# Layer-norm roots by Newton steps on GpSimd, and expert outputs summed feature-major, in a two-layer transformer kernel

## The diff under test

The norm's statistics end with a guess of the inverse root, made of the bits of variance plus epsilon (a shift, then a product with -1 and a constant), on VectorE. GpSimd takes three Newton steps on it (before: ScalarE's root of the reciprocal and one Newton step). The roots on ScalarE are gone, in both layers.

The expert down products of layer 0 are now one 128x512 product for each chunk, summed feature-major, and placed between the later chunks. The sum of the residual and the norm that they are added to is made feature-major too, by GpSimd, from the copies that ScalarE made (`featT`, `xnT`); it waits for the turned norm. The result goes straight into layer 1's condition; it is turned to tokens later, for layer 1's residual.

```diff
-            def down0(b, bk, *tiles):
-                pe.wait_ge(S["hid_ready"], C0 * (b + 1))
-                for t in tiles:
-                    for c in range(C0):
-                        r = mm(ps[:, bk, tile(t)], hid[:, c, tile(t)], vu[:, c, :], start=(c == 0), stop=(c == C0 - 1))
-                if t == NT - 1:
+            def down0(b, bk, *chunks):
+                for c in chunks:
+                    pe.wait_ge(S["hid_ready"], C0 * b + c + 1)
+                    r = mm(bank(bk), vu[:, c, :], hid[:, c, :], start=(c == 0), stop=(c == C0 - 1))
+                if c == C0 - 1:
                     r.then_inc(S["down_ps"], 1)
...
             for c in range(5, C0):
                 up0(0, c)
                 select0(0, c)
-            down0(0, 6, 0, 1, 2)
+                down0(0, 6, 2 * c - 10, 2 * c - 9)
+            down0(0, 6, 6)
             turn_norm(1, 5, 0)
-            down0(0, 6, 3)
+            down0(0, 6, 7)
             hash_mm(1, 4)
+            condition_in(0, 0, 0)
+            similarity(1, 5)
+            for c in range(1, HC):
+                condition_in(0, c, c)
             turn_x3(0, 7)
-            similarity(1, 5)
-            for c in range(HC):
-                condition_in(0, c, c)
+            condition_out(0, 6)
             turn_weights(1, 4)
-            condition_out(0, 6)
+            pe.wait_ge(S["x3_ready"], 1)
             project1(0, 1, 3, 7)
...
             for c in range(2, C0):
                 up0(1, c)
                 select0(1, c)
-            for t in range(NT):
-                down0(1, 4, t)
-                if t == 1:
-                    landmark_scores(0)
-                for u in ((), (0, 1, 2), (3, 4, 5), (6, 7))[t]:
-                    maxima(0, u)
-            turn_x3(1, 3)
+                if c >= 6:
+                    down0(1, 4, c - 6)
+            down0(1, 4, 2, 3, 4)
+            pe.wait_ge(S["silu_ready"], B * C0)
+            landmark_scores(0)
+            for u in range(3):
+                maxima(0, u)
+            down0(1, 4, 5, 6)
+            for u in range(3, 6):
+                maxima(0, u)
+            down0(1, 4, 7)
+            maxima(0, 6)
+            maxima(0, 7)
...
             condition_out(1, 4)
+            turn_x3(1, 3)
             maxima(1, 5)
             maxima(1, 6)
+            pe.wait_ge(S["x3_ready"], 2)
             project1(1, 2, 3, 4)
...
                 step(v.tensor_scalar(veps[:, b, :], mv[:, b, :, 1], EPS, None, ALU.add))
-                v.reciprocal(rinv[:, b, :], veps[:, b, :]).then_inc(S["mv_ready"], 1)
+                bits = root[:, b, :].bitcast(I32)
+                step(v.tensor_scalar(bits, veps[:, b, :].bitcast(I32), 1, None, ALU.arith_shift_right))
+                v.tensor_scalar(bits, bits, -1, ROOT_BITS, ALU.mult, ALU.add).then_inc(S["mv_ready"], 1)
...
-            def norm_root(b, layer):
-                act.wait_ge(S["mv_ready"], B * layer + b + 1)
-                f(root[:, b, :], rinv[:, b, :], ACT.Sqrt).then_inc(S["rstd_ready"], 1)
...
             def add_norm(b):
-                pool.wait_ge(S["n0_ready"], b + 1)
-                g_.tensor_tensor(base[:, b], x1[:, b], x2[:, b], ALU.add).then_inc(S["x12_ready"], 1)
+                pool.wait_ge(S["xn0_ready"], b + 1)
+                g_.tensor_tensor(featT[:, b, :], featT[:, b, :], xnT[:, b, :], ALU.add).then_inc(S["x12_ready"], 1)
                 pool.wait_ge(S["x12_ready"], b + 1)
+            def norm_newton(b, layer):
+                pool.wait_ge(S["mv_ready"], B * layer + b + 1)
+                for last in (False, False, True):
+                    step(g_.tensor_tensor(rinv[:, b, :], root[:, b, :], root[:, b, :], ALU.mult))
+                    step(g_.tensor_tensor(rinv[:, b, :], rinv[:, b, :], veps[:, b, :], ALU.mult))
+                    step(g_.tensor_scalar(rinv[:, b, :], rinv[:, b, :], -0.5, 1.5, ALU.mult, ALU.add))
+                    r = g_.tensor_tensor((rstd if last else root)[:, b, :], rinv[:, b, :], root[:, b, :], ALU.mult)
+                    if layer == 1 or not last:
+                        step(r)
+                if layer == 1:
+                    step(g_.tensor_scalar(totr[:, b, :], mv[:, b, :, 0], -1.0, None, ALU.mult))
+                    r = g_.tensor_tensor(rinv[:, b, :], totr[:, b, :], rstd[:, b, :], ALU.mult)
+                r.then_inc(S["rstd_ready"], 1)
...
                 if g == 6:
+                    norm_newton(0, 0)
                     add_norm(0)
             add_bias(1)
+            norm_newton(1, 0)
             add_norm(1)
```

More of the change, by code:

```diff
@@ L60 @@
 TURN_STEPS = 6
+ROOT_STEPS = 11
+roots_before = lambda n: min(max(n - 6, 0), B)
 SPLIT_STEPS = 3
+ROOT_BITS = 0x5F3759DF
 WINDOW = 2 * PARTS - 1
@@ L75 @@
 xn0_ps xn0_ready xn1_ps xn1_ready
-hash_ps hash_ready sim_ps cwp_ready cwT_ps cwT_ready up_proj_ps silu_ready sel_ps hid_ready down_ps x3_ready x12_ready
-x3T_ps x3T_ready h1_ps h1_ready y1_ps y1_ready
+hash_ps hash_ready sim_ps cwp_ready cwT_ps cwT_ready up_proj_ps silu_ready sel_ps hid_ready down_ps x3T_ready x12_ready
+x3_ps x3_ready h1_ps h1_ready y1_ps y1_ready
 l1q_ps l1k_ps l1v_ps l1q_ready l1k_ready bl1_ready lm_ready v1_ready l1_parts
@@ L390, in wait_row_part @@
                 if i < 2:
-                    sp.wait_ge(S["pool_step"], TURN_STEPS + SPLIT_STEPS * n + (1, 3)[i])
+                    sp.wait_ge(S["pool_step"], TURN_STEPS + SPLIT_STEPS * n + ROOT_STEPS * roots_before(n) + (1, 3)[i])
                 else:
@@ L717, in select0 @@
                     mm(bank(2 + n % 2), sel0[:, c, :], cwT[:, b, :], start=True, stop=True).then_inc(S["sel_ps"], 1)
-            def down0(b, bk, *tiles):
-                pe.wait_ge(S["hid_ready"], C0 * (b + 1))
-                for t in tiles:
-                    for c in range(C0):
-                        r = mm(ps[:, bk, tile(t)], hid[:, c, tile(t)], vu[:, c, :], start=(c == 0), stop=(c == C0 - 1))
-                if t == NT - 1:
+            def down0(b, bk, *chunks):
[3 more added lines that the diff above has]
+                if c == C0 - 1:
                     r.then_inc(S["down_ps"], 1)
             def turn_x3(b, bk):
-                pe.wait_ge(S["x3_ready"], b + 1)
-                turn(bk, x3[:, b], S["x3T_ps"])
+                pe.wait_ge(S["x3T_ready"], b + 1)
+                for t in range(NT):
+                    r = nc.tensor.transpose(ps[:, bk, tile(t)], featT[:, b, tile(t)], ident[:])
+                r.then_inc(S["x3_ps"], 1)
             def condition_in(b, c, bk):
@@ L1258, in norm_gain, with norm_scale @@
                 step(r)
-            def norm_newton(b, layer):
+            def norm_scale(b, layer, rows):
                 dve.wait_ge(S["rstd_ready"], B * layer + b + 1)
[L1262 to L1267, removed]
                 for t in range(NT):
@@ L1323, in experts_out @@
                 dve.wait_ge(S["down_ps"], b + 1)
-                v.scalar_tensor_tensor(out=x3[:, b].rearrange("p n f -> p (n f)"), in0=bank(bk), scalar=scale[:, 0:1],
-                                       in1=base[:, b].rearrange("p n f -> p (n f)"), op0=ALU.mult,
-                                       op1=ALU.add).then_inc(S["x3_ready"], 1)
+                v.scalar_tensor_tensor(out=featT[:, b, :], in0=bank(bk), scalar=scale[:, 0:1], in1=featT[:, b, :],
+                                       op0=ALU.mult, op1=ALU.add).then_inc(S["x3T_ready"], 1)
             def conditioned(b, bk):
@@ L1371, in _ @@
                     norm_gain(0, 0, rows0)
-                if (g, u) == (5, 13):
-                    norm_newton(0, 0)
                 if (g, u) == (5, 14):
@@ L1437, in _ @@
             norm_gain(1, 0, rows0)
-            norm_newton(1, 0)
             norm_scale(1, 0, rows0)
@@ L1515, in add_x3 @@
                 dve.wait_ge(S["xo_ready"], NG * (b + 1))
+                dve.wait_ge(S["x3_ready"], b + 1)
                 v.tensor_tensor(x4[:, b], O[:, b], x3[:, b], ALU.add).then_inc(S["x4_ready"], 1)
@@ L1744, in normalise @@
             def normalise(b):
-                act.wait_ge(S["rstd_ready"], B + 2 * b + 2)
+                act.wait_ge(S["rstd_ready"], B + b + 1)
                 for t in range(NT):
@@ L1773, in copy_x3 @@
             def copy_x3(b, bk):
-                act.wait_ge(S["x3T_ps"], b + 1)
-                f(featT[:, b, :], bank(bk), ACT.Copy).then_inc(S["x3T_ready"], 1)
+                act.wait_ge(S["x3_ps"], b + 1)
+                f(x3[:, b].rearrange("p n f -> p (n f)"), bank(bk), ACT.Copy).then_inc(S["x3_ready"], 1)
             def gelu_hidden(b, *banks):
@@ L1827, in _ @@
                     adapter_relu(0, 7, 0, P, bdn)
-                if (g, u) == (5, 9):
-                    norm_root(0, 0)
                 if (g, u) == (6, 11):
@@ L1843, in _ @@
             silu(0, 4, 5, 6, 7)
-            norm_root(1, 0)
             copy_norm(1, 5)
             copy_hash(1, 4)
-            copy_x3(0, 7)
             key_exp(1)
             gelu_hidden(0, 0, 1, 2, 3)
+            copy_x3(0, 7)
```

(9 more changed lines are left out.)

## The program it belongs to

```python
# adapter with norm (layer 0; layer 1 is alike, with the root as a division)
y = hidden + jnp.einsum('bsk,bkh->bsh', z, Wu) + bu
mu = jnp.mean(y, axis=-1, keepdims=True)
var = jnp.mean(jnp.square(y - mu), axis=-1, keepdims=True)
return (y - mu) * jax.lax.rsqrt(var + EPS) * g + b
...
# experts of layer 0: top 4 of 32 keys, width 32 each
for k in range(TOP_K):
    ik = idx[..., k]
    vd = values_down[ik]
    vu = values_up[ik]
    proj = jax.nn.silu(jnp.einsum('btd,btdp->btp', x, vd))
    o = jnp.einsum('btp,btpd->btd', proj, vu)
    out = out + o * w[..., k:k + 1]
return x + out * scale
```

## Baseline

| What | Value |
|---|---|
| median of 3 runs (lowest to highest) | 455.49 us (455.07 to 457.54) |
| the profiled execution: its time, its span | 454.47 us, 452.7 us |
| TensorE matmul busy | 417.4 us (92%) |
| VectorE, ScalarE, GpSimd busy | 278.8 us (62%), 246.1 us (54%), 130.4 us (29%) |
| granted TensorE clock, mean | 0.969 |
| clock in tenths, slices 11 and 12 of 40 (113 to 136 us) | 6 and 7 |
| chain that ended last, by engine | PE 65%, DVE 10%, SPq 7%, ACT 7%, issue 5%, DMA 4% |
| copy of batch 0's turned norm on ScalarE (line 1737) | 134.81 to 135.41 us |
| next score matmuls on the chain, from the last group's first on | 139.19 us |
| first score of layer 1's landmarks on the chain (line 761) | 205.29 us |

### Profiler output for the unedited kernel

How to read it: one execution, slowest core, us unless ns; L and a number is a source line. 1 busy time by engine, 2 the same in 40 slices (tenths; PEclk the granted TensorE clock), 3 DMA queues, 4 the chain that set the end, 5 groups by cost and what they waited for, 6 DMA issues and landing times.

```text
span 452.7 us, 7892 instructions
## 1 busy us (share of the span) xinstructions
PE 417.4 (92%) x2739; PEld 249.9 (55%) x2739; DVE 278.8 (62%) x653; ACT 246.1 (54%) x478; POOL 130.4 (29%) x173
## 2 busy tenths in 40 slices
PE   8989998999898889889898988999999999889997
PEld 5454222243122356337454545999789977783443
DVE  2878987877824264376489882466156635664564
ACT  1526666766667654462667655553465354752641
POOL 7472401111110001000183421466146624631100
PEclk9979999999679999999989999999999999999999
DMA  6572558000002000067136403000000000000000
GB/s 171 169 181 83 124 139 180 16 3 1 2 3 64 1 1 2 1 181 170 29 119 152 117 4 81 1 1 0 3 1 1 1 1 1 1 2 0 0 25 23
DMA packets 29501, 23.27 MB, mean 51 GB/s; under 512 B 14622, under 2 KB 26422, under 8 KB 29462
## 3 DMA queue, kind: packets, MB, share of 16 engines
q1 hardware_dynamic: 29462, 22.77, 19.7%
HBM read 17.29 MB, written 5.24 MB: 50 GB/s over the span
## 4 chain that ended last, share of the span: by engine, by line
PE 65%; DVE 10%; SPq 7%; ACT 7%; issue 5%; DMA 4%; POOL 0%; ACTq 0%; DVEq 0%; POOLq 0%
PE ps L1062 9%; PE ps L1053 8%; PE ps L588 5%; PE ps L578 4%; PE ps L556 3%; SPq L324 3%; SPq L369 3%; PE ps L723 2%; PE ps L1003 2%; DMA KS<-parts_layer 2%; PE ps L1032 2%; PE ps L903 2%; PE ps L1011 2%; PE ps L969 2%; PE ps L613 2%
## 5 line engine op out<-in xcount | busy, mean ns | idle before, releaser
L1815 ACT ACTIVATE PT<-ps 128x512 f32<-128x512 f32 x128 | 70.4, 600 | 37.9 <-PE ps L578 37.4
L1202 DVE TENSOR_REDUCE negm<-ps 128x1 f32<-128x512 f32 x112 | 71.5, 683 | 18.7 <-PE ps L556 18.4
L2146 POOL TENSOR_TENSOR late<-late 128x544 f32<-128x544 f32 (+3 forms) x48 | 44.1, 929 | 58.2 <-ACT late L1949 58.1
L1053 PE MATMUL ps<-late 128*128 128x136 f32 x384 | 53.0, 281 | 0.9 <-DVE late L1601 0.8
L1949 ACT ACTIVATE late<-ps 128x544 f32<-128x544 f32 (+1 forms) x60 | 31.5, 533 | 40.8 <-PE ps L1053 40.2
L578 PE MATMUL ps<-QS,KS 75*128 75x512 bf16 x128 | 49.7, 402 | 4.4 <-DMA QS<-negT 2.6
L1053 PEld LDWEIGHTS ps<-late 128*128 128x128 f32 x384 | 48.4, 190 | 3.6 <-DVE late L1601 3.2
L556 PE MATMUL ps<-KS,QS 72*128 72x512 bf16 x112 | 45.1, 410 | 0.4 <-DVE negm L1202 0.2
L1588 DVE SCALAR_TENSOR_TENSOR late<-ps,late 128x544 f32<-128x544 f32 (+3 forms) x48 | 24.1, 515 | 32.7 <-ACT late L1949 32.5
L1062 PE MATMUL ps<-late 128*128 128x136 f32 (+1 forms) x288 | 39.7, 281 | 1.0 <-DVE late L1588 1.0
L1062 PEld LDWEIGHTS ps<-late 128*128 128x128 f32 x288 | 38.4, 196 | 2.9 <-DVE late L1588 1.2
(11 more groups left out here) (284 smaller groups left out, 750.5 us busy)
## 6 DMA issues: line engine op xcount, KB each, us to landing
QS<-parts_layer SPq DMA_DIRECT2D x24, 120.0 KB
KS<-parts_layer SPq DMA_DIRECT2D x24, 120.0 KB
QS<-parts_layer SPq DMA_DIRECT2D x24, 96.0 KB
KS<-parts_layer SPq DMA_DIRECT2D x24, 96.0 KB
parts_layer<-early SPq DMA_DIRECT2D x16, 128.0 KB, 1.8
parts_layer<-QS SPq DMA_DIRECT2D x8, 160.0 KB, 1.8
parts_layer<-early SPq DMA_DIRECT2D x8, 160.0 KB, 1.9
xT<-in_xT SPq DMA_DIRECT2D x2, 256.0 KB, 3.0
```

The source lines that it names most:

```text
L1053: r = mm(head_ps(l, j, 0, WA), Wl[l][:, j, 0:P], Wl[l][:, j, :], start=True, stop=True)
L1202: v.tensor_reduce(negm[:, g % 2, u:u + 1], bank(m % 3), AX.X, ALU.max, negate=True).then_inc(S["smax_done"], 1)
L1815: f(PT[:, k % 2 * 4 + n % GH, :], bank(3 + n % 3), ACT.Exp, scale=MAPS).then_inc(S["exp_done"], 1)
L2146: g_.tensor_tensor(Fl[l][:, lo:hi, at:WA], Wl[l][:, lo:hi, at:WA], W2l[l][:, lo:hi, at:WA], ALU.subtract).then_inc(S["f_ready"], (hi - lo) ...
```

## A guess before measuring

It took TensorE to bound most of the four places changed. It gave its terms' sum as -5.4 us, kept 1.7 us back for new gaps, and predicted 451.8 us, 8 in 10 between 446.0 and 458.5 us.

## Measured

Change in run time: +1.3%.

The change made the kernel slower. Its undisturbed runs stand at 1.0131 of those of the kernel before, 95% interval [1.0106, 1.0156] (medians 459.74 us and 455.46 us, 22 runs each); 1.3% is 6.0 us. The profiled execution took 460.34 us, its span is 458.4 us.

What follows compares the result with a forecast made beforehand.

Steps and rivals of the forecast that it cites:

- -7: Attention of layer 0: 7 us gained, about 2 us from the table-load gap and 5 us from the slow clock stretch.
- +1.6: Last attention group of layer 0: GpSimd's add before the split of the maxima delays the scores, 1.6 us lost.
- -0.3: Expert stage: norm's turn 4.3 us later, later orders give back 2.1 us (batch 0) and 2.5 us (batch 1); 0.3 us gained.
- +0.5: Layer 1, inverse iterations: extra GpSimd steps, partly paid by table loads gone, 0.5 us lost.
- +0.8: Layer 1, tail: extra GpSimd steps, partly paid by table loads gone, 0.8 us lost.
- Attention, the step that failed: Layer 0's attention: without ScalarE's root, the table-load gap (about 2 us) and slow scores behind it (5 us) go.
- Order of the experts' work: Expert stage: five down products ahead of the last chunks start batch 1's statistics 3.7 us later, its turn 4.3 us later.
- The way to slower: TensorE's new waits before last attention group and norm's turn each bring low clock, 4 us each: 459 us; slower, chance 0.22.
- Batch 1's condition: After the expert stage, batch 1: later orders give back 2.5 us.
- Newton steps: GpSimd, 0.28 us a step: about 3 us in batch 1's expert-stage norm; layer 1, eight more steps per batch, 2.2 us.
- The wait before the last attention group: Layer 0's attention: add, split and store end near 140.8 us, scores had started at 139.2 us; 1.6 us lost.

## Afterwards

### Why the prediction was wrong

The measured 459.74 us lies outside the range of 446.0 to 458.5 us, and on the other side of the 455.5 us before. Two parts of the change made the loss: the order of TensorE's work in the expert stage, with batch 0's down products ahead of the last chunks (the early order; behind the chunk loop is the later order), and the Newton steps on GpSimd. The feature-major sum by itself did not. By the ratios to the kernel before, with the down products behind the chunk loop and the old roots the kernel took 0.9969 [0.9935, 1.0002]; with the roots moved to GpSimd as well 1.0062 [1.0017, 1.0108]; and with the down products ahead of the last chunks too, the change as it stands, 1.0131 [1.0106, 1.0156]. The steps are +0.9% for the roots and +0.7% for the order; the second is uncertain in size, since the intervals touch.

By another path the raw ratios give other sizes: the early order with the old roots took 1.0161 [1.0080, 1.0242], more than with both parts, and the roots moved alone 1.0131 [1.0052, 1.0211], four runs each. Much of the difference came with the clock, whose mean was 0.962 in the first of these two and 0.972 in the full change. An estimate that takes it out is a straight line through the runs compared (one slope, 2.9 us for each 0.01 of clock, and an own level for each kernel). Taken at one clock, the early order costs 3.4 us with the new roots and 4.3 us with the old; the new roots cost 3.4 us in the later order, 2.5 us in the early one and 4.3 us with the old expert code; the feature-major sum without either wins 2.4 us. Each of these is good to 1 to 1.5 us.

The prediction's own sum is also wrong: its five terms (-7, +1.6, -0.3, +0.5, +0.8) make -4.4 us, and not the -5.4 us that it went on with, so by its own terms it should have said 452.8 us.

- **Attention, the step that failed.** The prediction booked 7 us: 2 us for the gap at ScalarE's table loads and 5 us for the low clock behind it, which it took to follow from the gap. The gap follows from the loads; the low clock need not. In two kernels with the loads put back, TensorE waited 1.23 and 1.24 us, as before the change (1.24 us), and kept the full clock behind it (in the first 1.00 from 113 to 136 us, against 0.70 in the trace that the prediction was made from). The five traces without the loads have no low clock there, so that the loads make it more likely is not excluded; but with only the roots moved, the mean clock over the runs was 0.975, as in the kernel before (0.975). What the missing loads gain from the norm's statistics to the last group's maxima is 0.6 us (12.06 against 12.64 us at full clock). The price of the low clock was right for that one execution (4.8 us); it was taken for a cost of the code. The kernel's own runs, from 449 to 460 us, show how much executions vary.
- **Order of the experts' work: the mechanism was right, its gain was not.** The prediction said that batch 1's norm would be turned 4.3 us later, since the down products hold up the last chunk's gate; by the traces it is 4.4 us later, counted from the first weighted chunk of the expert stage, with a wait of 5.10 us. That the figure fits is in part luck. Four products stand ahead of the last chunk and not five, so the statistics start 3.4 us later and not 3.7 us; from there to the scaling it is 1.9 us longer (5.4 against 3.5 us) and not 1 us; and in the kernel before the norm was ready 0.9 us ahead of its turn. The prediction then booked 2.1 us given back before layer 1's first projection, and there the delay had grown to 5.7 us (37.9 against 32.2 us): behind the wait TensorE ran at 0.51 of full speed from 174 to 181 us, which is nearly all at the lower of its two levels. With only the down products moved behind the chunk loop, the wait fell to 1.64 us, the clock there stayed full, the turn came 3.5 us earlier (18.3 us), and the stretch to the projection took 31.8 us, with 1.4 us given back behind the turn. Since the mean clock over the runs is 0.972 with either order, the 3.5 us of delay are enough for the loss, and the low clock in that trace is not shown to add to it over the runs.
- **The way to slower** that the prediction named, with 459 us, was TensorE's new waits bringing the low clock. The long wait and the low clock behind it were there, at one of the two places named. That its time fits so well is luck: it laid the loss on the low clock, took the delay as paid for by the gains behind it, and counted 1.3 us for the steps in layer 1, where delay and steps cost 3.4 us each at one clock.
- **Batch 1's condition.** 2.5 us were booked for the turn and copy taken off the path; from the first projection to the third landmark maximum the pair of traces gives 1.8 us, both at full clock.
- **Newton steps.** Their pitch was right, 0.28 us a step: 3.3 us for the 12 of layer 0 (about 3 us booked) and 3.9 us for the 14 of layer 1's tail. What they cost on the path was not. In the tail the prediction counted 0.8 us; the copy of the turned norm is 1.3 us later, counted from the residual sum, and TensorE waits 1.04 us there. In layer 1's first norm it counted 0.5 us, and that is what two traces at full clock show (8.34 against 7.84 us). In layer 0 the steps make the turn 1.8 us later in the same order (18.3 against 16.5 us from the first weighted chunk), with a wait of 1.64 us against none. Against this stand the 0.6 us gained in attention, so the stages sum to 3.0 us of loss (1.3 + 0.5 + 1.8 - 0.6), where the runs show 0.9%, 4 us, or 3.4 us at one clock. With the roots moved in layer 0 alone the kernel was at 1.0029 [0.9977, 1.0081], so the runs do not settle how the cost divides between the layers; the stages give 1.2 us to layer 0 and 1.8 us to layer 1.
- **The wait before the last attention group** was predicted at 1.6 us. TensorE waits 0.78 us there, at full clock. With GpSimd's add moved behind the split the wait is gone, and the kernel is not shown to be faster: 1.0147 [1.0086, 1.0207].

The Trainium skill, in "TensorE: Matmul & The Clock Gate", section "Part 1: The HAM clock gate", says that the clock is 1.2 GHz by default and after idling, and 2.4 GHz after activity, and that the moment at which it rises varies from run to run. The traces agree with the two levels (0.50 and 1.00 of full speed). They show more than that moment vary: the same wait of 1.2 us in the same place was followed by the lower level in one execution and by the higher in two others.

### What to carry to other kernels

A stretch at the low clock in one trace is a fact of that execution. Before it is booked as a gain, see whether it stands in the same place in another kernel or run that has the same wait; here it did not, and most of the forecast gain hung on it. The same holds for stages compared between two traces: compare them only where the granted clock is the same in both. When work is moved forward to fill an engine, look at what stands behind it in that engine's order and whose chain starts there: 3.4 us of products ahead of the last chunk delayed the norm by as much, and the filler was then missing where the engine had to wait for the norm. Counting small operations on a slower engine is only fair with their full pitch (0.28 us here) and on the path: one ScalarE root whose table load lies under the statistics, with its one Newton step, was cheaper than the three Newton steps on GpSimd.

### What the runs showed of the hardware

- A wait of TensorE of 1.2 us at the same table loads was followed by 0.61 us scores in one execution and by 0.39 us scores in two others.
- All three profiled kernels with the down products ahead of the last chunks have TensorE below full clock behind the norm's turn. The change as it stands has 0.51 from 174 to 181 us; with the old roots the hash product takes 1.92 us, which took 1.05 us in the kernel before; with GpSimd's add behind the split it is 0.68 from 171.5 to 176.8 us. Their waits were 5.10, 3.22 and 5.10 us. Behind waits of 0.87 us at the same place (only the roots moved) and of 1.64 us (the products behind the chunk loop) the clock was full.
- Each run lists its mean clock. Over the runs compared, a straight line with one slope and an own level for each kernel gives 2.9 us for each 0.01 of clock. The full change has 0.972 on the mean, the kernel before 0.977 in its compared runs beside the experiments, so some 1.5 of the 6.0 us came with the clock.
- A table load of ScalarE takes 1.28 us in every trace here. The Trainium skill, in "ScalarE activation tables: per-element evaluation and per-set limits", section "What a function is on this engine", gives 1283 ns, and the traces agree.
